# Attention run-in of a two-branch transformer kernel: values inside the run-in, first maxima by key halves, state and level jobs placed between pairs of maxima

### What is the reference?

```python
# x is (4, 2048, 256); only the first half of the features enters attention
xh = x[:, :, :128]
x1 = layernorm(xh + mha(xh, wq1, bq1, wk1, bk1, wv1, bv1, wo1, bo1), g1, be1)
xs = holt(x, 0.1, 0.1)          # level and trend over the sequence, a scan
x2 = layernorm(xs[:, :, :128] + mha(xs[:, :, :128], wq2, ..., bo2), g2, be2)
y = concatenate([x1, x2]); y = layernorm(y + relu(y @ w_ff1.T + b_ff1) @ w_ff2.T + b_ff2)
# mha: 8 heads of 16, scores = q.k / 4, a = softmax(scores), o = a @ v, @ wo.T
x = _layernorm(x + y)
x = _layernorm(x + moe(x))      # 16 experts of 128, top 4 of 2 groups, and a shared expert
```

### What does the change do?

The values of branch 0 become jobs of the run-in (in the same place ahead of the maxima), so that TensorE no longer waits for all parts of queries and keys before the first maxima. The first unit takes its maxima by halves of the keys: 8 matmuls on half 1, then 8 on half 0, each pair of banks being one half; the stacks have a semaphore for each half. The other units are as before. The state sums come after pair 0 and their joining after pair 2. From pair 4 on two of three pairs are followed by a piece of the levels and the third by an idle matmul, where before each level piece stood beside an idle matmul after every pair.

```diff
--- before.py
+++ after.py
@@ -44,11 +44,12 @@
 ROW_STEP = SIDE // DK
 MAX_ROW = SIDE - 1
 PADS_BY_DVE = 3
-STACK = HALVES * len(Q_PART)
+STACK = len(Q_PART)
 QK_CHUNKS = NCH + OCH
 QK_ORDER = [("k", 2), ("k", 3), ("q", 0), ("q", 1), ("k", 0), ("k", 1)]
 V_TILES = 2 * TC
-LEVELS_FIRST, LEVELS_STRIDE = QUAD, 8
+LEVELS_FIRST, LEVELS_STRIDE = QUAD, 3
+IDLE = T
 WARM_UPS = 2
 LATER = ("ff_bias1", "ff_bias2", "gate_bias", "lower")
 VW = DK + 1
@@ -68,9 +69,13 @@
     return k % HALVES, k // HALVES
 
 
-def half_of(m):
-
-    return (m + LEAD + 1) % HALVES
+def max_of(m):
+
+    j = m % MAX_JOBS
+    if m < MAX_JOBS:
+        half = 1 - j // HALF_TILES
+        return half, j % HALF_TILES // 2, j % 2, half
+    return (m + LEAD + 1) % HALVES, j // 2 % TC, j // 2 // TC, j // 2 // TC
 
 
 def attention_plan():
@@ -89,7 +94,6 @@
     for i in range(QK_CHUNKS):
         at[5 + i, 1] = ("qk", 1, i)
     for i in range(NT // V_TILES):
-        dve_at["v", 0, i * V_TILES] = len(dve_at)
         at[6 + 3 * i, 12] = ("v", 1, i * V_TILES)
     at[UNITS_A - 1, 8] = ("y_turn",)
 
@@ -102,20 +106,30 @@
             into.append(("split", (m - 1) // MAX_JOBS))
 
 
-    run_in.append(("states",))
-    made = 0
+    def values(i):
+        dve_at["v", 0, i * V_TILES] = len(dve_at)
+        run_in.append(("v", 0, i * V_TILES))
+
+    for i in range(NT // V_TILES):
+        values(i)
+    pieces = 0
     for m in range(LEAD):
-        if m == HALVES:
-            run_in.append(("join_states",))
-        if m % LEVELS_STRIDE == LEVELS_FIRST and len(act_at) < NCH:
-            act_at["levels", len(act_at)] = len(act_at)
-            run_in.append(("level_states", len(act_at) - 1))
         block(m, run_in)
-        if m % HALVES and m > LEVELS_FIRST:
-            run_in.append(("keep_busy",))
-        if made < len(act_at) and ((m + 1 - LEVELS_FIRST) % LEVELS_STRIDE == LEVELS_STRIDE // 2 or m == LEAD - 1):
-            run_in.append(("levels", made))
-            made += 1
+        pair = m // HALVES
+        if m % HALVES == 0:
+            continue
+        if pair in (0, 2):
+            run_in.append(("join_states",) if pair else ("states",))
+        elif pair < LEVELS_FIRST:
+            run_in.append(("keep_busy", False))
+        elif (pair - LEVELS_FIRST) % LEVELS_STRIDE == 2 or pieces == 2 * NCH:
+            run_in.append(("keep_busy", True))
+        else:
+            i = pieces // 2
+            if pieces % 2 == 0:
+                act_at["levels", i] = len(act_at)
+            run_in.append(("levels" if pieces % 2 else "level_states", i))
+            pieces += 1
     for n in range(UNITS_A):
         for k in range(NT):
             jobs = []
...
@@ -203,7 +218,7 @@
 
             for j, part in enumerate(K_PART):
                 queue.dma_start(ks[SIDE * half + j:SIDE * (half + 1):ROW_STEP, h, :].bitcast(F32),
-                                k_part[part][h:DH:H, half * KEYS:(half + 1) * KEYS].bitcast(F32)).then_inc(stacked[h], 16)
+                                k_part[part][h:DH:H, half * KEYS:(half + 1) * KEYS].bitcast(F32)).then_inc(stacked[half][h], 16)
 
         def turn_weights(branch):
 
@@ -219,14 +234,14 @@
             for half in (1, 0):
                 for j, part in enumerate(Q_PART):
                     queue.dma_start(qs[SIDE * half + j:SIDE * (half + 1):ROW_STEP, h, :].bitcast(F32),
-                                    q_part[part][h:DH:H, :].bitcast(F32)).then_inc(done, 16)
-
-        def wait_stacked(engine, h, branches):
-
-            engine.wait_ge(stacked[h], 16 * STACK * branches)
-            engine.wait_ge(first_queries[h], 16 * STACK)
+                                    q_part[part][h:DH:H, :].bitcast(F32)).then_inc(done[half][h], 16)
+
+        def wait_stacked(engine, h, branches, half):
+
+            engine.wait_ge(stacked[half][h], 16 * STACK * branches)
+            engine.wait_ge(first_queries[half][h], 16 * STACK)
             if branches == 2:
-                engine.wait_ge(later_queries[h], 16 * STACK)
+                engine.wait_ge(later_queries[half][h], 16 * STACK)
 
 
         @block.sync
@@ -306,6 +321,10 @@
                     pe.wait_ge(dve_read, n - PAIRS + 1)
                 return p_dve[n % PAIRS]
 
+            def idle(bank, src, columns):
+
+                nc.tensor.matmul(bank[:, 0:columns], src[:, 0:T], src[:, 0:columns], start=True, stop=True)
+
             def project_qk(bank, branch, i):
 
                 x, c = QK_ORDER[i]
@@ -326,12 +345,16 @@
             def max_scores(m):
 
                 branch, c, h = unit_of(m // MAX_JOBS)
-                j = m % MAX_JOBS
-                half, t, kc = half_of(m), j // 2 % TC, j // 2 // TC
+                half, t, kc, _ = max_of(m)
                 side = m % 2
-                if j == 0 and c == 0:
-
-                    wait_stacked(pe, h, branch + 1)
+                if m < MAX_JOBS:
+                    if m % HALF_TILES == 0:
+
+                        wait_stacked(pe, h, 1, half)
+                elif m % MAX_JOBS == 0 and c == 0:
+
+                    for i in range(HALVES):
+                        wait_stacked(pe, h, branch + 1, i)
                 if side == 0:
                     banks = dve_banks(("max", m // 2))
                 banks = p_dve[DVE_AT["max", m // 2] % PAIRS]
@@ -436,14 +459,19 @@
                 nc.tensor.matmul(p_av[0:2 * NT, DH:2 * DH], sel[:, :], state_parts[:, :], start=True, stop=True
                                  ).then_inc(states_joined, 1)
 
-            def keep_busy():
-
-                nc.tensor.matmul(p_av[:, 2 * DH:3 * DH], xT[:, 0:T], xT[:, 0:DH], start=True, stop=True)
+            def keep_busy(states_read):
+
+                if not states_read:
+
+                    pe.wait_ge(parts_ready, QK_CHUNKS)
+                idle(p_av if states_read else p_act[SCORES - 1], xT, IDLE)
 
             def level_of_states(i):
 
                 bank = act_bank(("levels", i))
                 if i == 0:
+
+                    pe.wait_ge(parts_ready, QK_CHUNKS)
 
                     pe.wait_ge(states_set, 1)
                 nc.tensor.matmul(bank[:, :], states[:, :], lstate[:, i * TC:(i + 1) * TC, :].rearrange("s t u -> s (t u)"),
...
@@ -487,10 +514,6 @@
 
                     pe.wait_ge(parts_ready, i - SCORES + 1)
                 project_qk(p_act[i % SCORES], 0, i).then_inc(qk_made, 1)
-            for t0 in range(0, NT, V_TILES):
-                project_v(0, t0)
-
-            pe.wait_ge(parts_ready, QK_CHUNKS)
             for job in RUN_IN:
                 if job[0] in jobs:
                     jobs[job[0]](*job[1:])
@@ -607,10 +630,10 @@
             def take_max(m):
                 if m % 2 == 0:
                     return
-                n, j = m // MAX_JOBS, m % MAX_JOBS
-                t, kc = j // 2 % TC, j // 2 // TC
+                n = m // MAX_JOBS
+                _, t, _, col = max_of(m)
                 pair = full(("max", m // 2))[:, :, :].rearrange("p a c -> p (a c)")
-                nc.vector.reduce_max(mpart[n % 2][:, t, kc:kc + 1], pair, AX.X).then_inc(dve_read, 1)
+                nc.vector.reduce_max(mpart[n % 2][:, t, col:col + 1], pair, AX.X).then_inc(dve_read, 1)
 
             def split_max(n):
 
...
@@ -720,8 +744,6 @@
                 low_part(i)
 
             dve.wait_ge(bv_loaded, 16)
-            for t0 in range(0, NT, V_TILES):
-                take_v(0, t0)
             for job in RUN_IN:
                 if job[0] in jobs:
                     jobs[job[0]](*job[1:])
...
```

More of the change, by code:

```diff
@@ L184, in attention @@
         qk_made, hi_made, parts_ready, stacked = (
-            sem("qk_made"), sem("hi_made"), sem("parts_ready"), [sem(f"stacked{h}") for h in range(H)])
-        first_queries, later_queries = ([sem(f"{k}_queries{h}") for h in range(H)] for k in ("first", "later"))
+            sem("qk_made"), sem("hi_made"), sem("parts_ready"), [[sem(f"stacked{i}_{h}") for h in range(H)] for i in range(HALVES)])
+        first_queries, later_queries = (
+            [[sem(f"{k}_queries{i}_{h}") for h in range(H)] for i in range(HALVES)] for k in ("first", "later"))
         states_summed, parts_taken, states_joined, states_set = (
@@ L472, in _ @@
             jobs = {"max": max_scores, "o_sum": sum_quads, "o_tok": outputs_to_tokens,
-                    "o_feat": outputs_to_features, "project": project_out, "v": project_v, "y_turn": turn_first, "level_states": level_of_states, "levels": levels, "turn": levels_to_tokens, "states": sum_states, "join_states": join_states,
-                    "keep_busy": keep_busy,
+                    "o_feat": outputs_to_features, "project": project_out, "v": project_v, "y_turn": turn_first, "level_states": level_of_states, "levels": levels, "turn": levels_to_tokens, "states": sum_states, "join_states": join_states, "keep_busy": keep_busy,
                     "qk": lambda branch, i: project_qk(act_bank(("qk", branch, i)), branch, i).then_inc(act_full, 1)}
@@ L480, in _ @@
             for i in range(WARM_UPS):
```

(12 more changed lines are left out.)

### What did one profiled run look like?

One profiled execution on the slowest core, in us unless ns is written; L12 is line 12 of the kernel. 1 busy time (PEld: TensorE's weight loads), 2 busy tenths in 40 slices (PEclk: granted clock), 3 DMA queues, 4 the chain that ended last, 5 costly groups with the idle time before them and its releaser, 6 DMA issues. The chain is left out here.

```text
span 664.3 us, 10051 instructions; the slowest of 8 cores (650.2 to 664.3 us)
## 1 busy us (share of the span) xinstructions
PE 610.4 (92%) x3634; PEld 335.4 (50%) x3634; DVE 493.1 (74%) x665; ACT 384.2 (58%) x727; POOL 168.5 (25%) x208
## 2 busy tenths in 40 slices
PE   8997999999989999999999998899897898999994
PEld 4452333333323333333333332488776786888883
DVE  5568888877888988988978885368876869554444
ACT  3017887777777877878868878577531242222221
POOL 4994101121394430000000001222003523333220
PEclk9689999999999999999999999999897999999998
DMA  7545110000243321100000000291013122334321
GB/s 200 149 126 129 41 35 0 1 2 1 48 130 98 109 64 42 26 1 0 1 2 1 1 1 1 70 325 66 1 14 99 42 56 54 59 65 94 64 34 33
DMA packets 39753, 38.01 MB, mean 57 GB/s; under 512 B 24198, under 2 KB 28312, under 8 KB 39672
## 3 DMA queue, kind: packets, MB, share of 16 engines
q1 hardware_dynamic: 35544, 28.17, 18.2%
q0 software_dynamic: 4016, 9.19, 4.8%
q10 hardware_dynamic: 144, 0.00, 0.0%
HBM read 23.51 MB, written 1.11 MB: 37 GB/s over the span
## 5 line engine op out<-in xcount | busy, mean ns | idle before, releaser
L613 DVE TENSOR_REDUCE max_part<-p_pair 128x1 f32<-128x1024 f32 x256 | 305.4, 1221 | 57.9 <-PE p_pair L339 56.5
L590 ACT ACTIVATE prob<-p_score 128x512 f32<-128x512 f32 x512 | 270.8, 603 | 77.3 <-PE p_score L356 77.3
L339 PE MATMUL p_pair<-k_rows,q_rows 63*128 63x512 f32 x512 | 198.2, 467 | 18.4 <-ACT prob L590 5.2
L356 PE MATMUL p_score<-q_rows,k_rows 64*128 64x512 f32 x512 | 199.8, 464 | 2.8 <-ACT prob L590 2.8
L339 PEld LDWEIGHTS p_pair<-k_rows,q_rows 63*128 63x128 f32 x512 | 83.3, 187 | 192.1 <-ACT prob L590 143.1
L373 PE MATMUL p_av<-prob,v_ones 128*32 128x512 f32 x1024 | 136.4, 604 | 2.4 <-ACT prob L590 0.7
L356 PEld LDWEIGHTS p_score<-q_rows,k_rows 64*128 64x128 f32 x512 | 82.5, 184 | 12.8 <-ACT prob L590 12.5
L1387 DVE TENSOR_TENSOR act_lo<-gated,act_hi 128x512 fp32r<-128x512 f32 x52 | 48.3, 928 | 47.8 <-ACT act_hi L1276 47.6
L1291 ACT ACTIVATE gated<-p_unit 128x512 f32<-128x512 f32 x36 | 21.6, 599 | 106.2 <-PE p_unit L1086 83.8
L1668 POOL TENSOR_TENSOR gated<-gated,cw_all 128x512 f32<-128x512 f32 x32 | 43.9, 1376 | 112.6 <-ACT gated L1291 70.3
L1084 PE MATMUL p_unit<-h_feat,w_experts_high 128*128 128x512 f32 x144 | 58.2, 404 | 7.0 <-DVE gated L1379 7.0
(11 more groups left out here) (193 smaller groups left out, 704.2 us busy)
## 6 DMA issues: line engine op xcount, KB each, us to landing
cw_all<-cw_kept SPq DMA_DIRECT2D x32, 256.0 KB, 4.8
w_raw<-in_experts SPq DMA_DIRECT2D x17, 384.0 KB, 13.2
k_rows<-k_part SPq DMA_DIRECT2D x96, 64.0 KB, 2.1
q_rows<-y_feat POOLq DMA_DIRECT2D x96, 64.0 KB, 2.6
q_rows<-max_neg SPq DMA_DIRECT2D x128, 0.5 KB, 2.0
ff_raw<-in_ff POOLq DMA_DIRECT2D x8, 256.0 KB, 4.1
x_feat<-in_x_feat SPq DMA_DIRECT2D x4, 256.0 KB, 5.7
x_in<-in_x_own SPq DMA_DIRECT2D x2, 512.0 KB, 7.2
```

What stands on the lines that cost most here:

```text
L339: done = nc.tensor.matmul(banks[:, side, :], qs[row:row + MAX_ROW, h, q0:q0 + T], ks[row:row + MAX_ROW, h, kc * C:(kc + 1) * C], start=Tru ...
L356: nc.tensor.matmul(bank[:, :], ks[row:row + SIDE, h, key:key + T], qs[row:row + SIDE, h, c * C:(c + 1) * C], start=True, stop=True).then_i ...
L590: nc.scalar.activation(prob[k // QUAD % 2][:, k % QUAD, :], bank[:, :], ACT.Exp, scale=1.0 / DK ** 0.5).then_inc(act_read, 1)
L613: nc.vector.reduce_max(mpart[n % 2][:, t, kc:kc + 1], pair, AX.X).then_inc(dve_read, 1)
```

### How long did it take before?

| | us |
|---|---|
| median of 3 executions (lowest, highest) | 661.79 (658.57, 705.96) |
| the profiled execution | 666.08 |
| its span, slowest core (core 0) | 664.3, TensorE busy 610.4, VectorE 493.1, ScalarE 384.2 |
| spans of cores 0, 1, 6 | 664.3, 664.0, 659.5 |
| spans of cores 2, 3, 4, 5, 7 | 653.2, 656.5, 655.7, 650.2, 653.0 |
| mean granted TensorE clock, cores 0, 1, 6 | 0.976, 0.973, 0.977 |
| mean granted TensorE clock, cores 2, 3, 4, 5, 7 | 0.986, 0.982, 0.982, 0.997, 0.987 |

### What did the forecast say?

The run-in's bound was taken to depend on the core: TensorE at 1.2 GHz on core 0, VectorE busy 15.17 of 16.50 us on core 5. 656.5 + 1.8 (time over span) - 0.9 = 657.4, taken as 657.6 us, range 652.5 to 663.

### Did it help?

Slower: a run takes 1.3% more time than it did.

| | before | changed |
|---|---|---|
| median of 4 executions in the same comparison | 662.93 us | 673.68 us |
| ratio, 95% interval | | 1.0134 [1.0078, 1.019] |
| span of the slowest core in the profile | 664.3 us | 670.4 us (core 5) |
| TensorE busy on it | 610.4 us | 621.4 us |
| mean granted clock of the cores 0 to 7 | 0.973 to 0.997 | 0.961, 0.967, 0.960, 0.965, 0.959, 0.956, 0.995, 0.962 |

The change made the kernel 1.3% slower. The profile shows one execution of each kernel; its spans differ by 6.1 us (0.9%), less than the ratio says, but inside its interval.

The account below looks back on a forecast made before the run.

Parts of the forecast that it names:

- so that TensorE's idle time before the drop shrinks: Run-in, before the first maxima: first pair on half the stacks, states behind it, to shrink idle time, including a 1.19 us wait.
- the term of 7.97 us: Run-in: where all cores keep the clock, 7.97 us go from the late cores.
- the eight serial pairs as time of TensorE: First eight pairs of the run-in: matmuls one after the other, about 0.9 us each, 3.2 us more TensorE work.
- The rival: Run-in: serial pairs, clock falls as before or longer, ending at 666 us; slower by over 2% was given 0.03.
- twice 0.9 us, half a microsecond over a reduction: The rival's price for each of the eight serial pairs at 1.2 GHz in the run-in.
- The first pair started 1.8 us earlier: Start of the maxima: going on half of the stacks lets the first pair start about 1.8 us earlier.
- 0.9 us was forecast: First score of an undisturbed core: at 39.7 us, 0.9 us earlier.
- the 0.4 us of the forecast: Serial pair in the run-in: about 0.9 us, where two matmuls side by side cover 0.50 us.
- The part behind the first score was unchanged: After the run-in: the tail, with its own dips of the clock, was forecast to be unchanged.

### Why was the prediction wrong?

The prediction said 657.6 us (652.5 to 663) and no difference over 2%. The time was 673.68 us, outside the range, and the kernel was 1.3% slower where it should have been a little faster.

**The main cause.** The change made TensorE lose its 2.4 GHz clock in the run-in on nearly every core and keep 1.2 GHz until the first score. In the profile seven of eight cores had their first score at 50.6 to 57.2 us, where before three came at 48.4 to 48.9 us and the others at 40.4 to 43.6 us. The slowest core had it 6.1 us later (54.71 for 48.57 us), and its span grew by 6.1 us (670.4 for 664.3 us). Two parts of the change do this. Leaving out 8 of 13 idle matmuls does it by itself: with that left of the change, but the pairs side by side and the Holt state sums ahead of them, the ratio to the kernel before was 1.0075 [1.0034, 1.0115], and with 13 idle matmuls in the same kernel it was 0.9984 [0.9951, 1.0017]. The other part is taking the first unit's maxima by halves, so that a matmul on one half of the rows follows the other in place of running beside it. Alone in the kernel before it made the clock fall on eight of eight cores, with no first score before 51 us; its time, 1.0116 [0.999, 1.0243], is not clear of noise by itself. With the idle matmuls put back into the changed kernel, so that serial pairs and the state sums behind the first pair remained, the loss stayed: 1.0145 [1.0114, 1.0177].

**Why the clock was lost.** It depends on how many rows the matmuls use, and not only on whether TensorE is busy. The kernel before, with its 13 idle matmuls over 32 rows in place of 128, at the same places and of the same duration (0.79 us at 1.2 GHz), took 1.0117 [1.0069, 1.0165] of the time. All eight cores lost the clock, one of them at about 30 us after TensorE had been busy for all of the 8 us from 22 to 30 us, and all eight had 1.2 GHz from 32 to 50 us. What differs most is how long the low clock lasts: the slowest core before and the slowest core after both lost the clock between 20 and 22 us, but the first was back at 2.4 GHz after 38 us, and the second was busy for 32.50 of 32.50 us at 1.2 GHz, from 21.5 to 54 us. The Trainium skill, TensorE: Matmul & The Clock Gate, section on the HAM clock gate, says that the gate is set "based on how busy the PE has been recently". Its two levels, 1.2 and 2.4 GHz, are those of these stretches, but the busy time that the profile shows is not the measure: here the measurement decides.

**The step that failed: "so that TensorE's idle time before the drop shrinks", and that the clock is then kept.** In the sum it is the term of 7.97 us to be taken off the late cores; the slowest core had its first score 6.1 us later instead. The step was wrong twice. First, the idle time did not shrink but came together: from 16 to 22 us TensorE stood still for 10.0 us over the eight cores before and for 10.5 us after. With the states behind the first pair it had nothing to do from the values to that pair, and waited 1.45 to 3.08 us for the key stack on five cores. These five are the ones that lost the clock before 22 us; the three cores with 0.29 us or less did not. Before, the longest such wait was 1.65 us. Second, idle time was not what mattered most: with the states ahead again, the waits were gone, and the clock fell between 24 and 28 us all the same, on each of the cores 0 to 3, on one of them with TensorE busy for 3.86 of the 4 us in which it fell. The sum priced the eight serial pairs as time of TensorE, without their effect on the clock, and it had no term for the eight idle matmuls left out.

**The rival was right in kind and too small.** The prediction named serial pairs that let the clock fall "as before or longer", with 666 us. It priced the eight pairs at twice 0.9 us, half a microsecond over a reduction. At 1.2 GHz they took 1.22 us each, no more than a reduction (1.22 us as well), so that this price would come to nothing. What it left out is that the clock stayed down behind them: the stretch from the ninth pair to the first score took 17.1 us on the slowest core (37.60 to 54.71) and 9.6 us on the core that kept the clock (29.02 to 38.58), with level pieces of 2.07 us in place of 1.12 us. That is 7.5 us.

**What held.** The first pair started 1.8 us earlier, as estimated: at 18.6 us in the mean of the eight cores, for 20.4 us before. With the states ahead again it was 19.9 us, so that only a part of this comes from the half stacks. On the one core that kept the clock, the first score came at 38.58 us, 1.8 to 2.6 us earlier than on those that kept it before (40.41 to 41.17 us), where 0.9 us was forecast. The serial pair was over-sized: at full clock it covers 0.73 us where two side by side cover 0.50 us, 0.2 us more and not the 0.4 us of the forecast. So on this one core the order is better at full clock, as meant, and the price is paid by the clock. The part behind the first score was unchanged, as forecast: 615.7 us on the slowest core before and after.

**What stays open.** How the loss divides between the serial pairs and the idle matmuls: each brings the clock loss on every core of its profile, and together they cost no more than the missing idle matmuls alone (1.0076 for 1.0075, both with the states ahead). These are 0.75% where the whole change lost 1.34%; the intervals overlap, so the rest may be noise or the order of the states, which was not measured by itself. With serial pairs and missing idle matmuls both undone and the states ahead, seven of eight cores of the profile still lost the clock, for 10 to 17 us on six of them, and four before; the place of the level pieces may account for that, but the times do not differ. What first makes the clock fall on one core and not on another of the same program was not found.

### What carries over to other kernels?

An idle matmul is not always waste where TensorE stands between two clock levels: a run in which eight of 0.5 us each were missing was 0.75% slower than the kernel before, and the same run with them was not. It is no cure by itself either: put back beside serial pairs they gained nothing (1.0145 for 1.0134). Before thinning or reordering work on TensorE, look at the granted clock of every core in that stretch, and count the rows that each matmul uses as well as its time: with 13 idle matmuls in both, two matmuls side by side on different halves of the rows lost the clock on four of eight cores, the same two in sequence on all eight. When only some of the cores lose the clock before a change, a change has to be priced at both levels on all eight.

### What did the runs show of the hardware that was not expected?

- The clock fell with TensorE busy throughout (8.00 of 8.00 us from 22 to 30 us ahead of the fall, on a core with narrow idle matmuls), and in the changed kernel it did not return in 32.50 us of unbroken busy time.
- The rows of 13 matmuls decided it: 32 rows in place of 128, both 0.79 us at 1.2 GHz, cost 1.17% of the kernel's time [0.69, 1.65].
- Two matmuls of 512 columns on different halves of the rows cover 0.50 us together at full clock, one after the other 0.73 us; at half clock 0.79 and 1.22 us.
